# A graph layer's softmax stream: the node-number tile moves from PSUM to SBUF, and the bias addition moves from VectorE to GpSimd

**Profiler page.** How to read it: one execution, slowest core, us unless ns; L and a number is a source line. 1 busy time by engine, 2 the same in 40 slices (tenths; PEclk the granted TensorE clock), 3 DMA queues, 4 the chain that set the end, 5 groups by cost and what they waited for, 6 DMA issues and landing times.

```text
span 5588.9 us, 75596 instructions
## 1 busy us (share of the span) xinstructions
PE 4056.0 (73%) x18105; PEld 2830.9 (51%) x18105; DVE 3567.1 (64%) x10862; ACT 2783.9 (50%) x5993; POOL 3285.7 (59%) x3443
## 2 busy tenths in 40 slices
PE   3997776666662596577777776578777776797998
PEld 3554554544442595355555554456555554333565
DVE  5377766666667666577777776677777786622111
ACT  2365666666662232477777776544444442343222
POOL 0124777777774755677777776477777777012222
PEclk9998878778875598799888987798999998898999
DMA  4293555455541344445444444344444444200110
GB/s 129 67 280 102 144 140 140 138 140 140 140 131 48 108 139 128 138 135 135 135 136 136 136 136 115 109 131 133 133 133 133 133 133 129 86 23 28 34 34 27
DMA packets 349460, 658.87 MB, mean 118 GB/s; under 512 B 80930, under 2 KB 198704, under 8 KB 348760
## 3 DMA queue, kind: packets, MB, share of 16 engines
q0 software_dynamic: 156336, 433.90, 28.6%
q1 hardware_dynamic: 182928, 211.64, 12.8%
q10 hardware_dynamic: 9772, 8.50, 0.5%
HBM read 539.67 MB, written 115.45 MB: 117 GB/s over the span
## 4 chain that ended last, share of the span: by engine, by line
PE 20%; POOL 16%; issue 16%; DVE 9%; DMA 8%; ACT 1%; DVEq 1%; POOLq 0%; SPq 0%; ACTq 0%
POOL AR L1001 11%; DMA AR<-D_z,SRCI 7%; PE ps L1229 4%; PE ps L2669 4%; PE ps L2650 4%; PE ps L2357 3%; DVE AR L1088 2%; POOL AR L1685 2%; PE ps L2369 1%; POOL D_sx L1675 1%; DVE AR L1115 1%; POOL AR L1813 1%; DVE AR L1093 1%; PE ps L2273 1%; DMA D_sx<-AR 1%
## 5 line engine op out<-in xcount | busy, mean ns | idle before, releaser
L1001 POOL DMA_INDIRECT AR<-D_z,SRCI x1856 | 1777.5, 958 | 637.0 <-issue 498.1
L1229 PE MATMUL ps<-AR 128*128 128x264 f32 (+2 forms) x5568 | 1706.8, 459 | 359.5 <-DVE AR L1088 140.3
L1229 PEld LDWEIGHTS ps<-AR 128*128 128x128 f32 x5568 | 1209.1, 226 | 690.1 <-issue 286.8
L1001 POOL DMA_INDIRECT AR<-D_h,SRCI x904 | 870.0, 962 | 277.3 <-issue 246.2
L1115 DVE TENSOR_TENSOR AR<-ps,AR 128x264 f32 (+2 forms) x1392 | 588.0, 422 | 161.2 <-DVE AR L1115 136.0
L1276 ACT ACTIVATE AR<-iota_n,NREL 128x128 f32<-128x128 f32 x1856 | 587.6, 389 | 29.6 <-PE ps L1229 26.2
L1093 DVE TENSOR_TENSOR AR<-AR,ps 128x1024 f32<-128x1024 f32 x464 | 558.3, 1203 | 0.1
L1034 DVE TENSOR_TENSOR AR<-AR 128x128 f32<-128x128 f32 (+2 forms) x174 | 49.0, 282 | 674.6 <-SPq L982 674.4
L1287 ACT ACTIVATE AR<-AR,iota_p 128x1024 bf16<-128x1024 bf16 x348 | 394.7, 1134 | 21.0 <-DMA AR<-D_rel 21.0
L1289 ACT ACTIVATE AR<-AR,ones 128x1024 bf16<-128x1024 bf16 x348 | 399.5, 1148 | 11.4
L1293 ACT ACTIVATE AR<-ps 128x128 f32<-128x128 f32 (+2 forms) x174 | 47.1, 271 | 594.2 <-PE ps L1195 589.0
(11 more groups left out here) (446 smaller groups left out, 7700.2 us busy)
## 6 DMA issues: line engine op xcount, KB each, us to landing
AR<-D_rel SPq DMA_DIRECT2D x348, 256.0 KB
D_sx<-AR SPq DMA_DIRECT2D x8, 6370.0 KB
AR<-D_z,SRCI POOLq DMA_INDIRECT x1856
AR<-D_h,SRCI POOLq DMA_INDIRECT x928
D_y<-AR SPq DMA_DIRECT2D x106, 128.0 KB, 1.7
AR<-in_L_ffn_Wd SPq DMA_DIRECT2D x8, 1024.0 KB, 12.2
AR<-D_mask SPq DMA_DIRECT2D x58, 128.0 KB
D_h<-AR SPq DMA_DIRECT2D x49, 132.0 KB, 1.7
```

What stands on the lines that cost most here:

```text
L1001: e.indirect_dma_start(out=GV[:, u % 48, :], out_offset=None, in_=D_row[L.i], in_offset=bass.IndirectOffsetOnAxis(ap=SRCI[:, u:u + 1], axi ...
L1229: t = e.matmul(banks[n % 3][:, 0:YW], Sr[:, u % 8, :], GV[:, u % 48, L.GW - YW:L.GW], start=(i == 0), stop=(i == 1))
```

**Timings so far.**

- median of 3 runs: 5597.39 us (5590.89 to 5601.56)
- profiled execution: 5590.89 us, span in the trace 5588.9 us
- VectorE (DVE) busy: 3567.1 us, 64%
- GpSimd (POOL) busy: 3285.7 us, 59%
- TensorE (PE) busy: 4056.0 us, 73%
- ScalarE (ACT) busy: 2783.9 us, 50%
- L2: first and last selection matrix on VectorE: 3626.4 us and 4777.3 us

**Reference program.**

```python
# x: (6250, 256); src, dst: 106250 edges, sorted by dst
xn = _layernorm(x, axis=-1)
x = x + _L1_gnn_ref(xn, ..., src, dst) + _L1_mix_ref(xn[None], ...)[0]

# _L1_gnn_ref, second pass (one head, 256 wide)
z2 = h1 @ W2.T
e2 = _leaky((z2 @ a2[:OUT_DIM])[src] + (z2 @ a2[OUT_DIM:])[dst])
alpha2 = _segment_softmax(e2, dst, n)
out = jax.ops.segment_sum(alpha2[:, None] * z2[src], dst, num_segments=n)

# _L1_mix_ref, output half
attn = v + t2          # t2 = normalised q2 @ kv / sqrt(N)
return attn @ W_out + b_out
```

**Change tried.** Three things change, all in L2. `minus_n` lies in SBUF instead of PSUM bank 7. The weights of successive groups go to banks 6 and 7 in turn instead of to bank 6 alone, and TensorE's step `back` drops its wait for the previous group's `r_ready`. The addition of the bias tile `bo` to each of the 49 blocks of `X` (128x256, float32) leaves VectorE and is done by GpSimd between its gathers: ahead of unit 16(b+6) for block b, behind a wait for `o_added`.

```diff
@@ -909,7 +909,7 @@
         r_ready, s_ready, m_ready, slot_mm, slot_added, y_clear, den_ready, split_ready, scaled = [
             sem(n) for n in ("r_ready", "s_ready", "m_ready", "slot_mm", "slot_added", "y_clear", "den_ready", "split_ready", "scaled")]
         BK_AD, BK_T = banks[4], banks[5]
-        BK_W = (banks[6:8], [banks[6], banks[6]], [banks[6], banks[6]])
+        BK_W = (banks[6:8], [banks[6], banks[6]], banks[6:8])
 
         AR.reset()
         Yflat = AR.take(NB * 264)
@@ -927,7 +927,7 @@
         Sflat = Sr[:, :, :].rearrange("p a b -> p (a b)")
         sp_tmp, den = Sflat[:, 0:NB * 8], Sflat[:, 1024 - NB * 8:1024]
         mark_side = AR.at
-        minus_n = banks[7][:, 0:128]
+        minus_n = ART[:, NB * 257 + 1:NB * 257 + 129]
         WT = [ART[:, NB * 257 + 129 + 16 * i:NB * 257 + 145 + 16 * i] for i in range(2)]
 
         class Alone:
@@ -990,10 +990,14 @@
                 e.indirect_dma_start(out=GV[:, u, :], out_offset=None, in_=D_row[0],
                                      in_offset=bass.IndirectOffsetOnAxis(ap=SRCI[:, u:u + 1], axis=0)).then_inc(row_in[u % 10], 16)
 
-        def stream_gpsimd(e, L, begun=0):
+        def stream_gpsimd(e, L, begun=0, tile_added=None):
             GV = g_of(L)
             for u in range(begun, NU):
                 n = L.u0 + u
+                if tile_added and u % 16 == 0 and 0 <= u // 16 - 6 < NB:
+                    b = u // 16 - 6
+                    e.wait_ge(tile_added, b + 1)
+                    e.tensor_tensor(X[:, b, :], X[:, b, :], bo[:, :], ALU.add)
                 if u >= 48 and u % 2 == 0:
                     e.wait_ge(slot_mm, L.s0 + (u - 48) // 2 + 1)
                 if n >= 10:
@@ -1209,8 +1213,6 @@
                 e.wait_ge(ex_ready, L.k0 + k + 1)
                 if L.i == 1 and k:
                     e.wait_ge(m_ready, 4 * (L.k0 + k))
-                if L.weighted:
-                    e.wait_ge(r_ready, L.k0 + k)
                 w = BK_W[L.i][(L.k0 + k) % 2]
                 e.transpose(w[:, 0:P], B2[0:P, :], ident[0:P, 0:P])
                 e.matmul(w[:, 128:128 + H], OHROW[0:1, :], DD[0:1, 0:H], start=True, stop=True).then_inc(al_ps, 1)
@@ -2076,8 +2078,6 @@
                 if 0 <= b < NB:
                     e.wait_ge(o_ps3, b + 1)
                     e.tensor_tensor(X[:, b, :], X[:, b, :], BK_O[:, 0:256], ALU.add).then_inc(o_added, 1)
-                    e.wait_ge(o_added, b + 1)
-                    e.tensor_tensor(X[:, b, :], X[:, b, :], bo[:, :], ALU.add)
 
 
             def after_quad0(self, e, r):
@@ -2772,7 +2772,7 @@
             stream_gpsimd(e, L1)
             meet(e, 9)
             z2_gpsimd(e)
-            stream_gpsimd(e, L2)
+            stream_gpsimd(e, L2, 0, o_added)
             meet(e, 11)
             route_gpsimd(e)
             ffn1_gpsimd(e)
```

**Predicted.** The prediction took GpSimd's gathers to set the pace in stream L2, with VectorE waiting for rows. It summed 5597 + 42 (additions on GpSimd) - 2 (tail) = 5637 us, with a range of 5621 to 5656 us.

**After the run.** New time over old: 1.0105, so slower.

The changed kernel takes 5653.79 us (median of 4 runs, 5653.1 to 5654.59) against 5597.57 us for the kernel before on the same chip: the ratio is 1.0105, with a 95% interval of 1.0093 to 1.0117. It is slower by 56 us.

What follows compares the result with a forecast made beforehand.

Steps and rivals of the forecast that it cites:

- GpSimd sets the pace of the second attention stream: In stream L2, GpSimd issues one gather unit every 1.26 us with no longer gap and waits for nobody.
- 49 additions cost 42 us: Between GpSimd's gathers in L2, each 128x256 bias addition costs 0.85 us including dispatch: 42 us, all on the path.
- Moving the tile of negated numbers from PSUM to SBUF only lengthens VectorE's waits: VectorE's L2 comparisons save some 90 ns each, about 85 us over 928, only lengthening waits except behind the last gather.
- The second weight bank and the dropped wait are worth nothing: In L2, the wait dropped in `back` frees TensorE, which doesn't set the pace; given no gain.
- The tail gains at most 3 us: Behind L2's last gather, 8 quads of four matrices each save 0.09 us per matrix: at most 3 us.
- its high end: Upper end of the range, 5656 us: each GpSimd addition costs 1.25 us, as when colliding with a busy VectorE.

**Why the prediction had the direction right and missed the larger cost.**

**GpSimd sets the pace of the second attention stream: right.** The prediction read from the trace that GpSimd issued one gather every 1.26 us with no longer gap while VectorE waited for rows. After the change the loss lies on GpSimd: its gather phase is 63.7 us longer (1168.4 to 1232.1 us), and VectorE's wait for rows grew from 171.8 to 306.8 us. Work taken from VectorE was worth nothing there.

**49 additions cost 42 us: the direction right, the size too large.** With the bias additions alone moved to GpSimd the kernel took 5621 us against 5599 us, 22 us more. The addition runs for 0.74 us and takes over 0.14 us of the gap ahead of the next gather, so the way between two gathers grows by 0.61 us, not by 0.85 us. 49 of them are 30 us, and the gathers became 5 ns shorter each in that run, which gives back 4 us. The prediction took the mean of two other GpSimd operations and added dispatch on top. The Trainium skill, in "Perfetto Trace Analysis", section "GPSIMD Engine Instruction", advises timing GpSimd by the spacing of starts rather than by the reported duration; the spacing here gives 0.61 us where the duration says 0.74 us.

**Moving the tile of negated numbers from PSUM to SBUF only lengthens VectorE's waits: wrong, and this is the main cause of the measured outcome.** The prediction counted what the comparison saves on VectorE, some 90 ns each (it saved 42 ns, 392 to 350, which cost the forecast nothing since VectorE waits), and gave the move no effect on GpSimd. The move by itself made the kernel slower by 33 us (5632 against 5599 us). A gather's mean went from 956 to 997 ns and its longest from 1198 to 1997 ns, while the median stayed at 946 ns: most gathers are untouched.

VectorE makes the selection matrices in quads, four comparisons back to back, four quads to a group of 16 gathers. Beside each quad that follows straight on the second scan of the softmax reference (a running maximum, also on VectorE) one gather is kept until the quad is over, 0.68 us in the mean, and mostly ends 0.64 us after it; beside the other quads none took over 1.1 us. One gather in each of 58 groups makes 39 us. With a wait between the comparisons, so that the same reads leave gaps, the longest gather was 1221 ns and the kernel took 5606 us, within the uncertainty of the kernel before beside it (5603 us). So it is the unbroken run of SBUF-reading comparisons that costs, not the reads as such. Why only the quad behind the scan does it was not tested. The changed kernel shows the same: one gather of 1.4 to 1.75 us beside each such quad and none over 1.1 us beside the others.

What the two engines contend for isn't visible in a trace. By the Trainium skill, "SBUF — State Buffer", section "Who interferes with whom", VectorE and GpSimd share one pair of SBUF ports as an exclusive lock, and an operation like this comparison can take it. That most held gathers end at a fixed 0.64 us after the quad agrees with that, and so does the kernel before, in which with the tile in PSUM no gather beside such a quad took over 1.12 us. The same section of the Trainium skill says that a VectorE operation with two SBUF inputs contends only with GpSimd instructions that read SBUF, and infers that it spares the generation of descriptors. Here, with the comparison in the form with two tensor inputs, both in SBUF, the gathers took 1068 ns and the kernel 5728 us, so these gathers, which take their row numbers from a tile in SBUF, are not spared. Whether that reading is what waits, and why that form costs more, stays open.

**The second weight bank and the dropped wait are worth nothing: right.** With them and the tile, the bias on VectorE, the kernel took 5635 us; with the tile alone 5632 us. The intervals overlap.

**The tail gains at most 3 us: right.** From the last gather to GpSimd's next instruction the time fell from 28.68 to 26.82 us.

The prediction's 5637 us was thus 42 us for the additions less 2 us for the tail. The runs give 22 us for the additions and 33 to 36 us for the tile, in sum 55 to 58 us, and 56 us was measured. The step that failed is the one that gave the tile's move no cost on GpSimd. The term for the additions was 20 us too large, and the term for the tile was missing; the two errors partly hid each other. The time landed near the upper end of the range for a reason that the range was not made for: its high end assumed additions of 1.25 us each.

**What to carry to other kernels.**

Before VectorE's operand is moved from PSUM to SBUF beside a stream of GpSimd-issued gathers, count the move on GpSimd as well as on VectorE. Here a scan with four SBUF-to-SBUF comparisons straight behind it kept single gathers for up to 1 us, and a PSUM operand or a wait between the comparisons let them through. If one engine's instruction starts are evenly spaced and the others wait for it, work moved to it is paid in full and work taken off the others is worth nothing. In judging it, look at the longest duration of a line beside its median: with the tile alone in SBUF 54 of 728 gathers took 1.1 us or more, and the median hid them. Then look at what stood ahead of the instruction beside the long ones: the same comparisons held a gather in one place of four.

**What the runs showed that had not been expected.**

- With the tile in SBUF and nothing else changed, a quad of comparisons held a gather only where it followed straight on the second scan of the softmax reference: 44 of 44 such quads did, 0 of 136 others. The same scan and quad with the tile in PSUM, where the quad takes longer (1.33 against 1.08 us), left every gather at 1.12 us or less.
- A wait between the comparisons made a quad longer by 0.43 us in the mean (1.14 to 1.57 us), and yet took the cost of the tile in SBUF from 33 us down to about 3 us, each against the kernel before in the same set, because another engine gets in.
- The gathers were 5 ns shorter with the bias additions on GpSimd and the tile in PSUM than in the kernel before. In the kernel before, 10 of the 13 gathers over 1.1 us (of 754, from 3700 to 4650 us) ended 0.81 to 0.84 us after VectorE's bias addition, which reads `X` and `bo` from SBUF; with that addition gone from VectorE one gather over 1.1 us was left. So an operation with two SBUF inputs seems to hold a gather too, by about 0.2 us.
- The gap of 0.30 us ahead of a gather is 0.16 us when a GpSimd addition stands before it.
